# One more chunk pair of each tile multiplied by split weights, and the split steps moved

## The diff under test

The strings change. In TILE_EVENTS event 0 turns from a native F to a split W of VectorE, event 1 from V to F, and event 4 from F to V. A tile then has five full split pairs and one H for four and one H; GpSimd has four rests a tile as before (events 4, 7, 9, 11), and VectorE two (events 0 and 12) for one. In FIRST_EVENTS (the first two tiles) event 7 turns from F to W. The rings of high and low buffers grow by one. As a split pair can now be the first of layer 1, `high1` gets the wait for the accumulator and the start flag. The direct maps of the first tile are kept later on ScalarE, the gather starts at slot 33 of a block for 30, and ten small matmuls are added at event 10 with the keep-awake matmuls moved to the head of a slot.

```diff
-TILE_EVENTS = "FVR0F0FV0HTVWFF"
-FIRST_EVENTS = "FFR0F0FF0FKTWFF"
+TILE_EVENTS = "WFR0V0FV0HTVWFF"
+FIRST_EVENTS = "FFR0F0FW0FKTWFF"
-NSPLIT = 9
-NLOW = 8
+NSPLIT = 10
+NLOW = 9
-GATHER_AT = {30: 0, 54: 2}
+GATHER_AT = {33: 0, 54: 2}
-AWAKE_AT = {-2: 7, 1: 5}
+AWAKE_AT = {-2: 7, 1: 5, 10: 10}
@@ square
+                if e == first["R", 1]:
+                    keep_maps(0, i)
@@ relu0
+                if tile > 0:
+                    keep_maps(tile, i)
+
+            def keep_maps(tile, i):
+
                 if tile >= QUARTERS and tile % QUARTERS == 0:
                     act.wait_ge(direct_feats, tile // QUARTERS + i)
-                act.activation(dims_of(0, tile)[NEXT:P], a[NEXT:P], ACT.Relu).then_inc(direct_ready, 1)
+                act.activation(dims_of(0, tile)[NEXT:P], acc[tile % 2][NEXT:P], ACT.Relu).then_inc(direct_ready, 1)
@@ high1
+                wait_acc(e, i)
                 ...
                         pe.matmul(acc[tile % 2], w[:, split_chunks.index(c), n, :],
-                                  zh[:, half(e), n * COLS:(n + 1) * COLS], start=False, stop=False)
+                                  zh[:, half(e), n * COLS:(n + 1) * COLS],
+                                  start=(opens(e) and n == 0 and w is w1h), stop=False)
@@ slots_of (TensorE)
+                if e in AWAKE_AT:
+                    stay_awake(AWAKE_AT[e], acc[1][:, 0:P])
                 ...
-                if e in AWAKE_AT:
-                    stay_awake(AWAKE_AT[e], acc[1][:, 0:P])
```

## What the kernel has to compute

```python
z0 = jnp.einsum('bid,bjd->bdij', x0, x0).reshape(B, D, F0 * F0)
cur0 = jax.nn.relu(jnp.einsum('bdk,kl->bld', z0, W0))
next_h, direct0 = jnp.split(cur0, 2, axis=1)
z1 = jnp.einsum('bid,bjd->bdij', x0, next_h).reshape(B, D, F0 * Fk)
cur1 = jax.nn.relu(jnp.einsum('bdk,kl->bld', z1, W1))
result = jnp.concatenate([direct0, cur1], axis=1)
return jnp.sum(result, axis=-1)
```

## Baseline

| what | us |
|---|---|
| median of 3 runs (lowest, highest) | 779.88 (778.63, 783.58) |
| the profiled execution, its time | 782.73 |
| its span in the trace | 780.9 |
| TensorE matmul busy | 761.4 (97%) |
| VectorE busy | 696.5 (89%) |
| GpSimd busy | 590.0 (76%) |
| ScalarE busy | 496.0 (64%) |
| VectorE multiply, 320 of them | 381.1 busy, 1214 ns each |
| GpSimd rounding rest, 120 of them | 288.9 busy, 2409 ns each |
| VectorE rounding rest of layer 1, 34 of them | 78.1 busy, 2297 ns each |
| ScalarE rounding of layer 1, 154 of them | 157.8 busy, 1045 ns each |

### One profiled run, no edit

How to read it: one execution, slowest core, us unless ns; L and a number is a source line. 1 busy time by engine, 2 the same in 40 slices (tenths; PEclk the granted TensorE clock), 3 DMA queues, 4 the chain that set the end, 5 groups by cost and what they waited for, 6 DMA issues and landing times.

```text
span 780.9 us, 10685 instructions
## 1 busy us (share of the span) xinstructions
PE 761.4 (97%) x2970; PEld 511.0 (65%) x2970; DVE 696.5 (89%) x642; ACT 496.0 (64%) x670; POOL 590.0 (76%) x421
## 2 busy tenths in 40 slices
PE   6989999999999999999999999999999999999998
PEld 6745566666766776666666667667666667666665
DVE  7787999989899999998999898998999999998984
ACT  2556566767666766666677666667766667766652
POOL 6777488888888888888888888888888884433353
PEclk9999999999999999999999999999999999999999
DMA  8499999989999799997999979998998979999690
GB/s 284 102 227 224 239 258 254 244 205 219 254 250 247 191 227 239 252 262 195 259 238 243 250 171 232 248 254 217 255 276 205 250 200 253 237 245 267 193 286 14
DMA packets 70622, 178.96 MB, mean 229 GB/s; under 512 B 22406, under 2 KB 27482, under 8 KB 70339
## 3 DMA queue, kind: packets, MB, share of 16 engines
q1 hardware_dynamic: 61251, 176.22, 89.6%
q0 software_dynamic: 9344, 2.41, 2.6%
HBM read 175.92 MB, written 2.63 MB: 229 GB/s over the span
## 4 chain that ended last, share of the span: by engine, by line
PE 80%; POOL 7%; ACT 4%; DVE 3%; DMA 3%; issue 2%; SPq 1%; POOLq 0%; ACTq 0%
PE psum L1063 33%; PE psum L1112 11%; PE psum L1075 9%; PE psum L1119 6%; PE psum L1046 6%; POOL zl L588 5%; PE psum L1082 4%; ACT zh L860 3%; PE psum L1018 2%; DMA products<-x_dram 2%; PE psum L1040 2%; PE psum L1026 2%; DVE products L678 1%; POOL rows L579 1%; PE psum L1158 1%
## 5 line engine op out<-in xcount | busy, mean ns | idle before, releaser
L678 DVE TENSOR_TENSOR products<-products,psum 128x1024 f32<-128x1024 f32 x320 | 381.1, 1214 | 18.1 <-DMA products<-x_dram 9.7
L588 POOL TENSOR_TENSOR zl<-products,zh 128x1024 fp32r<-128x1024 f32 x120 | 288.9, 2409 | 98.6 <-ACT zh L860 97.2
L579 POOL DMA_INDIRECT rows<-tbl_dram,ids_now x292 | 297.4, 1018 | 78.0 <-issue 70.1
L1063 PE MATMUL psum<-products,w 128*128 128x512 f32 x664 | 311.4, 594 | 2.4 <-DVE products L678 2.4
L860 ACT CAST zh<-products 128x1024 fp32r<-128x1024 f32 x154 | 157.8, 1045 | 89.4 <-DVE products L678 89.1
L1063 PEld LDWEIGHTS psum<-products,w 128*128 128x128 f32 x664 | 125.6, 189 | 108.2 <-issue 91.2
L854 ACT ACTIVATE zh<-psum 128x1024 fp32r<-128x1024 f32 (+1 forms) x128 | 117.3, 916 | 98.0 <-PE psum L1046 97.9
L686 DVE TENSOR_TENSOR zl<-psum,zh 128x1024 fp32r<-128x1024 f32 x96 | 117.0, 1219 | 14.4 <-ACT psum L855 14.4
L1112 PE MATMUL psum<-zh,w1h 128*128 128x512 f32 x276 | 121.2, 439 | 0.0
L855 ACT ACTIVATE psum<-psum 128x1024 f32<-128x1024 f32 (+1 forms) x128 | 116.3, 908 | 0.8
L1112 PE MATMUL psum<-zh,w1l 128*128 128x512 f32 x276 | 108.2, 392 | 0.0
(11 more groups left out here) (90 smaller groups left out, 575.1 us busy)
## 6 DMA issues: line engine op xcount, KB each, us to landing
products<-x_dram SPq DMA_DIRECT2D x320, 256.0 KB, 6.3
products<-x_dram SPq DMA_DIRECT2D x640, 128.0 KB, 6.5
rows<-tbl_dram,ids_now POOLq DMA_INDIRECT x292, 5.0
x_dram<-xrows SPq DMA_DIRECT2D x31, 80.0 KB
products<-small_dram SPq DMA_DIRECT2D x1, 1600.0 KB, 6.8
w<-w_dram SPq DMA_DIRECT2D x1, 1280.0 KB, 12.6
top<-top_dram SPq DMA_DIRECT2D x2, 512.0 KB
products<-w0a_dram SPq DMA_DIRECT2D x1, 448.0 KB, 7.5
```

The costliest lines, as they stand in the source:

```text
L579: pool.indirect_dma_start(rows[:, f * DIM:(f + 1) * DIM], None, tables[f], bass.IndirectOffsetOnAxis(ap=ids_now[:, f:f + 1], axis=0)).then ...
L588: pool.tensor_tensor(zl[:, lo(e), :], products[:, prod(e), :], zh[:, half(e), :].bitcast(F32), ALU.subtract).then_inc(low_p, 1)
L678: dve.tensor_tensor(to, to, hid[:, tile % 2:tile % 2 + 1, :].to_broadcast([P, PAIR, COLS]), ALU.mult).then_inc(multiplied, 1)
L1063: ins = pe.matmul(acc[tile % 2], w1[:, c + n, :], products[:, prod(e), n * COLS:(n + 1) * COLS], start=(opens(e) and n == 0), stop=(closes ...
```

## A guess before measuring

TensorE was taken to bound the steady tiles, with VectorE close behind. Saving 0.34 us in each of 32 tiles gave 11 us, less 3.5 for waits 7.5 us: 772.5 us predicted, range 765 to 784.

## On the chip

The kernel now needs 3.2% more time.

The changed kernel took 806.86 us (median of 4 runs, 804.83 to 809.73) beside 781.73 us for the kernel before (4 runs): a ratio of 1.032, with a 95% interval of 1.0279 to 1.036. It is slower by about 25 us. The profiled execution took 806.8 us, its span is 805.0 us.

What follows compares the result with a forecast made beforehand.

Steps and rivals of the forecast that it cites:

- 3.5 us in all for waits: Whole kernel: about a third of the 11 us gain taken off for waits, leaving 7.5 us.
- the loss of its rest at event 1: GpSimd's queue at event 1: without that rest, VectorE's new rest at slot 14 should mostly find no GpSimd rest running.
- TensorE's saving: TensorE, each of 32 tiles: a split pair of 1.38 us for a native one of 1.72 saves 0.34 us.
- The sum of 11 us: TensorE over 32 tiles: 0.34 us saved in each, 11 us if TensorE stays the bound.
- the forecast 1.36: TensorE in a block of four tiles: the claimed saving of 0.34 us in each tile.
- the 2 us that were estimated: First tiles: ten small matmuls cost TensorE at most about 2 us, where it may be waiting anyway.
- VectorE's room: VectorE, each tile: 21.3 us busy plus 1.2 for the new rest is 22.5, just fitting TensorE's 22.7.
- The DMA share: DMA engines in the steady tiles: share rises from 0.96 to 0.975.
- The other side: New rest meets GpSimd, takes 2.4 us; VectorE needs 23.7 us a tile, becomes bound: about 802 us; slower by over 1%: 0.16.

## Review

### Why the prediction was wrong

The prediction was 772.5 us, faster by about 1%; measured were 806.9 us, slower by 3.2%.

**The main cause.** GpSimd takes its instructions in order. In each tile it computes four rounding rests, the low parts of split products, which TensorE waits for; between them it gathers rows for later blocks, which nobody waits for soon. The change moved one rest from event 1 to event 4 (letters of a tile's string, counted from 0), so that all four (events 4, 7, 9, 11) now lie in one bunch with four row gathers between them. From the first rest to the end of the last the bunch takes 14.3 us; TensorE then needs 6.3 us and ScalarE 3.3 us before the next bunch may start. This loop of 23.9 us became the pace, where TensorE's own work is 22.6 us a tile in the mean and 21.3 us in two tiles of four. The number that shows it: with only the 15 gathers of a block that stand inside the bunch (GpSimd busy for 51% of the span) the kernel took 805.6 us, with only the 24 outside it 772.5 us, without the gathers of blocks 1 to 7 770.1 us. In the kernel before, the rest of event 1 stood apart from the others, and TensorE waited 4.3 us in all for GpSimd's rests; in the changed kernel 25.2 us.

**The step that failed.** The prediction compared the engine times of a tile (VectorE 22.5 us, TensorE 22.7 us) and allowed 3.5 us in all for waits. GpSimd stood in it only as something that makes VectorE stand still, and the loss of its rest at event 1 was taken as a gain. That this rest comes back at event 4, and what it then meets in GpSimd's own queue, was no term of the sum. In its place the runs showed a wait of TensorE for GpSimd's rests that grew from 4.3 to 25.2 us. GpSimd's busy share, 76% before and after, doesn't show it, since the share says nothing of when a rest is ready. With that split alone moved to event 4 and VectorE's work as before, the kernel took 830.2 us.

**TensorE's saving.** That a split pair of 1.38 us replaces a native one of 1.72 held: in the time of TensorE event 0 takes 1.72 us as a native pair and 0.92 us as a split one, with 0.46 us for its rest later. The sum of 11 us was too large even where GpSimd's queue is free: without the gathers of blocks 1 to 7 the changed kernel took 770.1 us and the kernel before 773.2 us, so 3.1 us. A block of four tiles shrank by 0.73 us for the forecast 1.36. Three of its tiles are 0.31 to 0.36 us shorter each, as forecast; the fourth is about 0.28 us longer, and in it TensorE, never idle in that stretch before, stands for 0.34 us until VectorE's rounding for layer 0 is done. The early tiles of the same two kernels first gained 2.8 us and then, between 80 and 101 us, lost 3.2: TensorE waited 2.0 us for VectorE there where it had waited 0.5, and its granted clock was 0.86 and then 0.80 from 90 to 100 us where it had been 1.00. In the last tile TensorE waited another 2.0 us for GpSimd's rests, where it had waited for none. The ten small matmuls ran from 39.4 to 41.8 us, about the 2 us that were estimated.

**VectorE's room.** Forecast was that the second rest takes about 1.2 us and just fits, 22.5 us of VectorE's work in a tile of 22.7. The rest took 1.21 to 1.23 us in the steady blocks. The total was not borne out: with the old rest standing still for longer VectorE was busy for some 22.9 us of a tile in the changed kernel (85.55 of 90 us, tiles of 24.1 us), and without gathers for 21.5 us (85.74 of 90, tiles of 22.6), where TensorE was busy all but 0.34 us of 90. So it fits only as long as the rests are not held up. The DMA share, forecast to rise to 0.975, fell to 0.85 to 0.89 in most steady stretches as the tiles got longer.

**The other side.** The strongest way to slower was that the new rest meets a rest of GpSimd and takes 2.4 us, for 802 us. The time was near, the mechanism was not: the new rest met none. It was the old rest, of event 12, that stood still for longer, up to 3.9 us in the steady blocks for up to 3.0, beside GpSimd's rests, which now came later; with VectorE's rests reading PSUM, so that none stood still, the kernel took 801.2 us, so that is 5.7 us of the loss. The mechanism of the forecast shows in part where the rest is added and GpSimd's split is left at event 1: there the new rest met GpSimd's in one tile of four and took 3.38 us, VectorE's rests took 2.19 us in the mean and the kernel 826.0 us, with a lower granted clock (0.973 to 0.990) as a part of it.

### What to carry to other kernels

For an engine that takes its work in order, don't stop at its busy share: write down what stands between two of its results that others wait for, and add up the loop that leads from the last of them back to the first of the next round. An instruction that nobody waits for soon (a gather for a later block) is nearly free beside that loop and lengthens every round inside it; here the 15 gathers of a block inside the bunch cost 35 us over none and the 24 outside it 2. Moving work to where there is idle time can fail as well, as the 865.7 us with all gathers put outside the bunch show: the loop leaves GpSimd 9.5 us a tile there, and ten or eleven gathers in a row need 12 to 15.

### What the runs showed of the hardware

VectorE's rest of two SBUF operands and GpSimd's rest did not run side by side: in the changed kernel one started 0.23 us after GpSimd's of 2.40 us (419.43 us) and took 3.25 us, ending 1.08 us after it, and with one operand in PSUM all 66 took 1.21 to 1.23 us. The Trainium skill's page "SBUF — State Buffer", section "Who interferes with whom", says that a VectorE instruction with two SBUF inputs contends with a GpSimd instruction that reads SBUF and one with at most one SBUF input, outside the two-port modes, does not; the runs agree. A start ahead of GpSimd's rest did not help where a gather was running: VectorE's rest at 442.91 us began 0.35 us before GpSimd's, beside the gather of 442.30 to 443.26 us, and took 3.85 us, ending 1.10 us after GpSimd's.

The standstill also went the other way, onto gathers: in the changed kernel one issued beside VectorE's undisturbed rest took 1.97 us (545.40 us, the rest ran from 545.33 us), one without it 0.94 to 0.96. With VectorE's operand in PSUM the mean gather took 952 ns, for 1081 in the changed kernel. The same section of the Trainium skill's page "SBUF — State Buffer" tells of a probe in which tensor_tensor did not stall the DMAs that GpSimd issues; here it lengthened these indirect ones by about 1 us, and the measurement decides.

The granted clock of TensorE stayed at 1.00 in the steady stretches of the changed kernel, but was 0.96 to 0.98 in those of two experiments with longer single waits: the added rest alone (up to 5.9 us for VectorE) and all gathers outside the bunch (up to 3.7 us for GpSimd). In the first of the two TensorE was busy for 1.82 of the 4 us from 244 to 248 us, and the granted clock was 0.50, the lower of its two levels, in the next 4 us.
